# Attention with a gated output on eight cores: the builds, the gate and the projection in 64-row matmul tiles that fill two banks at once

## The chip, the cores and the metric

One Trainium2 chip. The same program runs on its 8 cores, each with its own quarter of one of the two batches; the cores do not speak to each other. The metric is the time of the slowest core in microseconds.

## The reference

```python
x = L0_attn_x                                   # [2, 8192, 1024]
xn = _layernorm(x)
s = attn_ref(xn, ...)                           # 16 heads of 64
g = _silu(ffn_ref(xn, ...))
x = x + s * g

# attn_ref: h = layernorm(x) * scale + bias
c_q, c_kv = h @ w_down_q.T, h @ w_down_kv.T     # 512 wide
q, k = rope(c_q @ w_up_q.T), rope(c_kv @ w_up_k.T)
v = c_kv @ w_up_v.T
attn = softmax(q @ k.T / 8)
out = (attn @ v) @ w_out.T + residual           # residual = xn

# ffn_ref
result = x @ base_w.T + base_b
gating = softmax(x @ router_w.T + router_b)     # 8 experts
return result + 2 * einsum(x @ lora_A, lora_B, gating)
```

The sum of residual and product in `s * g` is split: g is kept, and e = x + xn * g is kept beside it, so that the output is (attn @ v) @ w_out.T * g + e.

## The kernel before

A core has 2048 queries and all 8192 keys of its batch. The heads are worked on two at a time, in eight groups (NG). All of it is written as one list of stages, ORDER, which each engine's program walks through, doing its own part of each stage. What stands in the list ahead is thus ahead in every engine's queue, and each engine works strictly in that order.

Phase 1 (`_phase1`) normalizes the rows, transposes them, computes the compressed rows c_kv (all 8192, also written to memory as ckv_h) and c_q, and builds keys and values of group 0. It uses `_build_job`.

The loops (`_steps`) are 2048 steps of 128 keys by 512 queries by two heads: group g of 256 steps, in it four query chunks c of 64 steps k. Step i has the exponential of the scores (`exp`, line 1163, on a tile of 128x1024), the scores of step i + 2 (`qk`, lines 671 and 673: one matmul for each head in half the rows of the array, into two banks, together), and at odd k the products of probabilities with values (`av`, line 693, eight matmuls in column tiles of 32) and with ones (line 702, the row sums) of two steps. Scores have four of the eight PSUM banks in two pairs (bank 2s and 2s + 1), products have banks 4 and 5; banks 6 and 7, called b0 and b1, are for everything else.

That is done in slots, one at each even k but 2 and 4. In groups 0 to 6, `_pulls` lays out for a slot what builds the keys, values and queries of the next group from ckv_h, and the gate of the feed-forward part: parts of two matmuls with 128 contraction rows (key `kp` line 626, query `qp` line 630, gate `u` line 743) or of eight for values (`v`, line 652), and single ones (rotation `rot` and `qrot`, line 644; router `lm`; transpose `gmt`). Two parts make one slot. Keys use b0, values, queries and gate b1. VectorE empties them: two rope products (lines 880, 882) and the add after the rotation (line 901), a copy for values (line 912), a multiply-add for the gate (line 1008). A gate tile of 128 rows comes in two halves of 512 columns, each with its exponential on ScalarE (`eu`, line 1183), the add of one, four reciprocals of 128 columns (line 1024), and four passes g, xn, xg, e, placed one a step behind the fill. At k = 4 the slot belongs to the denominators of the chunk before (`bc`, line 711, a fp32 product), whose copy, four reciprocals (line 941) and multiply follow on VectorE one a step.

In group 7 the slots hold the output projection, `pp` for the last four row tiles (seven of eight head pairs) and `po` for the others, three parts a slot (line 783), bank b0 for the first 512 columns and b1 for the second. A short tail (`pf`) adds the eighth head pair for the last four tiles.

Chunks of ckv_h and of the rope table come through rings of three buffers, loaded by SyncE (`kin`): table first, then chunk. `take` and `give` on TensorE wait for an emptied bank and signal a full one; `full` and `emptied` are the semaphores with counts from the list.

Of the kernel before, what the change touches and what calls it, by code (L numbers as in the profile page):

```python
# [17 lines left out]
NG = 8  # L18
# [90 lines left out]

def _number(order):  # L110

    for st in order:
        for key in (st, st[:-1]):
# [24 lines left out]

def _ffn_job(n):
    tt, what = divmod(n, 4)  # L140
    if what == 0:
        out = _parts(("lm", tt), "b1", 1)
# [4 lines left out]
    if what == 1:  # L147
        return _parts(("gmt", tt), "b1", 1)
    return _parts(("u", tt, what - 2), "b1", 9)


def _pulls(g):
# [4 lines left out]
    lo, hi = 64 * g // 7, 64 * (g + 1) // 7  # L157
    done = lo
    for ch in range(16):
        job = _build_job(g + 1, ch)  # L160
        job[0] = [("kin", 16 * g + ch + 2)] + job[0]
        if ch == 0 and g < 6:
            job[0] = [("wu", g + 2)] + job[0]
        out += job
        if done < lo + (hi - lo) * (ch + 1) // 16:
            out += _ffn_job(done)
            done += 1
        if len(out) % 2:
            out.append([])
    return [out[i] + out[i + 1] for i in range(0, len(out), 2)]  # L170
# [62 lines left out]
def _steps():  # L233
# [4 lines left out]
    last = "b0"  # L238

    def after(step, *stages):  # L240
        later.setdefault(step, []).extend(stages)

# [3 lines left out]
    for i in range(NT):  # L246
# [12 lines left out]
        if k == 4 and e:  # L259
            _use(("bc", e - 1), "b0" if last == "b1" else "b1")  # L260
            yield ("bc", e - 1)
            for p in range(4):
                after(i + 1 + p, ("rcp", e - 1, p))
            after(i + 5, ("aomul", e - 1))
            if g == NG - 1 and c:
                after(i + 6, ("po_ready", c - 1))
# [9 lines left out]
        if k % 2 == 0 and k not in (2, 4):  # L276
            if g < NG - 1:
                slots += 1
                while (size - len(pulls)) * 120 < size * slots:
                    for st in pulls.pop(0):  # L280
                        yield st
                        last = WHERE.get(st[:-1], last)
# [3 lines left out]
                        if st[0] == "u" and st[3] == 8:  # L286
                            for d, what in ((3, "eu"), (5, "es1"),
                                            (6, "rec0"), (7, "rec1"),
                                            (8, "rec2"), (9, "rec3"),
                                            (10, "g"), (11, "xn"),  # L290
                                            (12, "xg"), (13, "e")):
                                after(i + d, (what, st[1], st[2]))
            else:
                for part in queue[:3]:
                    last = WHERE[part[0][:-1]]
                    yield from part
                queue = queue[3:]
# [17 lines left out]
def _pp_parts():  # L315
# [3 lines left out]
    for tt in range(12, 16):  # L319
        for h in range(2):  # L320
            out += _parts(("pp", tt, h), f"b{h}", 7)
# [4 lines left out]
def _po_parts(n):  # L326
    out = []
    for j in range(4):
        tt = 4 * n + j
        for h in range(2):  # L330
            out += _parts(("po", tt, h), f"b{h}", 8)
# [15 lines left out]
def build_nc():  # L347
# [59 lines left out]
    ffn_loraB = T("ffn_loraB", [64, D], BF16)  # L407
# [3 lines left out]
    ffn_gm = T("ffn_gm", [128, 64], BF16)  # L411
    ffn_gt = T("ffn_gt", [64, 128], BF16)
# [37 lines left out]
    ffn_u = ar[:, 18432:18944]  # L450
    ffn_es = ar[:, 18944:19456]
    ffn_r = ar[:, 19456:19968]
    ffn_xn = ar[:, 19968:20480]
# [52 lines left out]
    names = (["ph0", "ph1", "wb0", "wb1", "g_cast", "v_beta", "a_pf", "pf", "p_add", "p_pe", "v_bn", "v_agg", "v_nm", "v_ws", "v_c",  # L506
# [50 lines left out]
    def tensor_program(pe):  # L557
# [5 lines left out]
        def give(key, i):  # L563
            i.then_inc(full(key)[0], 1)

        for st in ORDER:
# [43 lines left out]
            elif kind in ("kp", "qp"):  # L610
# [23 lines left out]
                if p == 3:  # L634
                    give(key, i)
# [803 lines left out]
```

## Time and profile before

| | |
|---|---|
| median of 3 runs | 2339.21 us (2336.45 to 2339.54) |
| the profiled execution | 2337.78 us |
| its span, slowest core | 2336.2 us (all cores 2325.6 to 2336.2) |
| TensorE matmul busy | 2191.0 us, 94% |
| weight loads busy | 765.6 us, 33% |
| VectorE busy | 1013.0 us, 43% |
| ScalarE busy | 2114.4 us, 91% |
| GpSimd busy | 103.3 us, 4% |
| moved | 216 MB, mean 92 GB/s |

Busy time counts from an instruction's start to its end. Engines start the next instruction before the last one has left the pipeline, so means of one instruction and distances of starts differ, and a busy share is not how much of an engine's rate is used. Line numbers are those of the kernel before.

### The profile page before, as it was taken

To read this page: it belongs to the slowest core of one execution; us is meant where nothing else is said; L and a number is where in the kernel's file an instruction comes from. 1 tells how busy PE (TensorE), PEld (TensorE's weight loads), DVE (VectorE), ACT (ScalarE), POOL (GpSimd) and SP (SyncE) were. 2 spreads that over 40 slices of the span, in tenths; PEclk is the share of its full clock that TensorE was granted. 3 is DMA by queue.
4 is the path that set the end of the run, shared out by engine and by line. 5 is a ranking of instruction groups with operands and counts; after the bars stand their busy time and mean duration, and the time that the engine had idled before them with its cause. 6 is when DMAs were issued, how large, how long until landed. Compare 5 with 4: busy or idle time off the path is not lost.

```text
span 2336.2 us, 52955 instructions; the slowest of 8 cores (2325.6 to 2336.2 us)
## 1 busy us (share of the span) xinstructions
PE 2191.0 (94%) x21232; PEld 765.6 (33%) x21232; DVE 1013.0 (43%) x1696; ACT 2114.4 (91%) x2293; POOL 103.3 (4%) x164
## 2 busy tenths in 40 slices
PE   3999799999999999999999999999999999989996
PEld 3455333333333323233333233333333333322222
DVE  4579334444344344443354435443444444432223
ACT  1557499999999999999999999999999999989996
POOL 1000100000000000000000000000000000000000
PEclk9999999999999999999999999999999999999998
DMA  8468542222122312222232212221222122162332
GB/s 272 144 207 269 142 107 67 84 62 64 62 80 66 96 41 88 76 57 71 71 103 66 60 54 85 71 69 44 93 67 75 45 82 84 29 185 71 98 89 101
DMA packets 131946, 216.06 MB, mean 92 GB/s; under 512 B 23072, under 2 KB 88096, under 8 KB 129664
## 3 DMA queue, kind: packets, MB, share of 16 engines
q1 hardware_dynamic: 103008, 165.22, 23.1%
q0 software_dynamic: 28704, 47.46, 7.1%
q8 instruction: 179, 2.93, 0.5%
q14 instruction: 55, 0.45, 0.1%
HBM read 178.73 MB, written 41.42 MB: 94 GB/s over the span
## 4 chain that ended last, share of the span: by engine, by line
ACT 53%; PE 36%; DVE 5%; DMA 3%; issue 3%; SPq 0%; DVEq 0%; POOL 0%; ACTq 0%; POOLq 0%
ACT probs L1163 52%; PE ps L671 9%; PE ps L693 8%; PE ps L606 4%; PE ps L702 3%; PE ps L783 3%; PE ps L626 2%; PE ps L652 2%; PE ps L711 1%; DMA arena<-xb 1%; DVE st_bn L825 1%; PE ps L743 1%; DVE rec_sb L941 1%; PE ps L592 1%; PE ps L580 1%
## 5 line engine op out<-in xcount | busy, mean ns | idle before, releaser
L1163 ACT ACTIVATE probs<-ps 128x1024 bf16<-128x1024 f32 x2048 | 1959.1, 1031 | 67.1 <-PE ps L673 50.9
L671 PE MATMUL ps<-qt_d,arena 64*128 64x512 bf16 x1024 | 394.4, 385 | 29.8 <-ACT probs L1163 28.8
L671 PE MATMUL ps<-qt_d,k 64*128 64x512 bf16 x1024 | 395.3, 386 | 20.3 <-ACT probs L1163 19.2
L702 PE MATMUL ps<-probs,ones 128*32 128x512 bf16 x4096 | 400.1, 380 | 0.0
L673 PE MATMUL ps<-qt_d,k 64*128 64x512 bf16 x1024 | 396.8, 388 | 0.0
L673 PE MATMUL ps<-qt_d,arena 64*128 64x512 bf16 x1024 | 396.2, 387 | 0.0
L693 PE MATMUL ps<-probs,v 128*32 128x512 bf16 x4096 | 316.8, 386 | 0.0
L693 PE MATMUL ps<-probs,arena 128*32 128x512 bf16 x4096 | 316.1, 385 | 0.7 <-ACT probs L1163 0.7
L880 DVE TENSOR_TENSOR ab_buf<-ps,trig_r 128x512 bf16<-128x512 f32 x160 | 110.2, 689 | 351.0 <-PE ps L626 264.1
L671 PEld LDWEIGHTS ps<-qt_d,arena 64*128 64x128 bf16 x1024 | 94.5, 92 | 410.4 <-issue 399.9
L671 PEld LDWEIGHTS ps<-qt_d,k 64*128 64x128 bf16 x1024 | 94.5, 92 | 390.3 <-issue 376.1
L652 PE MATMUL ps<-wu_d,ckv_in 128*128 128x128 bf16 x2048 | 159.8, 221 | 17.5 <-DVE qt_d L901 17.1
L626 PE MATMUL ps<-ckv_in,wu_d 128*128 128x512 bf16 x512 | 154.7, 384 | 9.0 <-DVE k L901 4.6
L606 PE MATMUL ps<-arena 128*128 128x512 bf16 x640 | 153.9, 389 | 0.8 <-DVE arena L869 0.8
L702 PEld LDWEIGHTS ps<-probs,ones 128*32 128x32 bf16 x4096 | 110.4, 97 | 112.1 <-issue 1.5
L652 PEld LDWEIGHTS ps<-wu_d,ckv_in 128*128 128x128 bf16 x2048 | 118.8, 98 | 77.5 <-issue 71.3
L1008 DVE SCALAR_TENSOR_TENSOR arena<-ps,st_d,ffn_bias 128x512 f32<-128x512 f32 x32 | 24.0, 751 | 217.6 <-PE ps L752 217.6
L1024 DVE RECIPROCAL arena<-arena 128x128 f32<-128x128 f32 x128 | 111.2, 917 | 2.6
L941 DVE RECIPROCAL rec_sb<-rec_sb 128x128 f32<-128x128 f32 x124 | 109.7, 922 | 2.5
L882 DVE TENSOR_TENSOR ab_buf<-ps,trig_r 128x512 bf16<-128x512 f32 x160 | 108.8, 680 | 0.0
L693 PEld LDWEIGHTS ps<-probs,v 128*32 128x32 bf16 x4096 | 62.0, 94 | 120.5 <-issue 120.5
L1142 ACT ACTIVATE ckv_in<-ps,vecs 128x512 bf16<-128x512 f32 x64 | 43.9, 686 | 63.4 <-PE ps L606 63.4
(113 smaller groups left out, 1678.3 us busy)
## 6 DMA issues: line engine op xcount, KB each, us to landing
ckv_in<-ckv_h SPq DMA_DIRECT2D x112, 512.0 KB, 3.9
arena<-xb SPq DMA_DIRECT2D x80, 512.0 KB, 7.2
trig_r<-trig SPq DMA_DIRECT2D x128, 256.0 KB, 2.7
ge_h<-arena POOLq DMA_DIRECT2D x64, 256.0 KB, 3.4
k<-ge_h SPq DMA_DIRECT2D x12, 1024.0 KB, 6.0
ckv_h<-ckv_in POOLq DMA_DIRECT2D x16, 512.0 KB, 6.8
out<-arena POOLq DMA_DIRECT2D x12, 512.0 KB, 6.8
xnt_h<-arena POOLq DMA_DIRECT2D x4, 1024.0 KB, 8.7
```

The source lines that it names most:

```text
L606: i = pe.matmul(psum(st), w(k)[:, 128 * m:128 * (m + 1)], xhT(cc)[:, 512 * k:512 * (k + 1)], start=(k == 0), stop=(k == 7))
L626: i = pe.matmul(psum(key), wu(g, 0, p), ckv_chunk(g, ch)[:, 512 * p:512 * (p + 1)], start=(p == 0), stop=(p == 3))
L652: i = pe.matmul(psum(key)[:, 128 * j:128 * (j + 1)], ckv_chunk(g, ch)[:, 512 * k + 128 * j: 512 * k + 128 * (j + 1)], wu(g, 1, k), start=( ...
L671: pe.matmul(bank(2 * s), k_res(g)[0:64, 128 * k:128 * (k + 1)], qt(g, 0, 64, c), start=True, stop=True)
L673: pe.matmul(bank(2 * s + 1), k_res(g)[64:128, 128 * k:128 * (k + 1)], qt(g, 64, 128, c), start=True, stop=True).then_inc(SEM[f"s_full{s}"], 1)
L693: pe.matmul(bank(4)[32 * q:32 * (q + 1), :], v_res(g)[:, 128 * (k + t) + 32 * q: 128 * (k + t) + 32 * (q + 1)], prob(2 * j + t, q // 2), s ...
L702: i = pe.matmul(bank(5)[q:q + 32, :], ones[:, :], prob(2 * j + t, h), start=(k == 0), stop=(k == NK - 2))
L880: v.tensor_tensor(ab(q, 0), psum(key), trig(g, ch, 0), ALU.mult)
L882: v.tensor_tensor(ab(q, 1), psum(key), trig(g, ch, 1), ALU.mult).then_inc(emptied(key)[0], 1)
L941: link(v.reciprocal(rec_sb[:, o], rec_sb[:, o]))
L1024: link(v.reciprocal(ffn_r[:, o], ffn_r[:, o]))
L1163: a.activation(probs[:, 1024 * (i % R):1024 * (i % R + 1)], score(i), AF.Exp, scale=0.125)._wait_ge(SEM[f"s_full{s}"], i // 2 + 1).then_in ...
```

## The change

Six things are changed; phase 1, the scores and the products are as they were.

- Keys, queries, rotations, gate and projection (`kp2`, `qp2`, `rot2`, `qrot2`, `u2`, `po2`, `pp2`) are each computed for two banks together: two chunks of 512 rows, or the two column halves. A contraction of 128 rows becomes two of 64, in the upper and the lower half of the array. In the first half of a fill the upper rows go to the first bank and the lower to the second; in the second half they are crossed, behind a wait on the semaphore `half`. A slot holds four such matmuls (two for a rotation, six in one of eight gate parts).
- Order: per pair of chunks four key slots, four value slots (b0, then b1), an empty slot ("gap"), two rotation slots; for the first two pairs four query slots, a gap and two rotation slots more; then at most one job of the gate. One entry per slot, 124 slots a group (k = 4 is used too). The denominator product takes b0 in the next gap.
- The gate's exponential, add and the eight reciprocals are for all 1024 columns; the reciprocals stand one a step from i + 6 to i + 13, the last passes to i + 21.
- In group 7 a slot has one part, and two where k is a multiple of 8; the sum of projection and e is one pass of 1024 columns.
- SyncE loads the chunk first, then the table.
- The low-rank weights and the transposed gate factors stand in both halves of the partitions (one more load, one more small VectorE instruction per tile).

```diff
+PAIRS = {"kp2": "kp", "qp2": "qp", "rot2": "rot", "qrot2": "qrot"}
+def _fills(st):
+    if st[0] in PAIRS:
+        return [(PAIRS[st[0]], st[1], st[2] + q) for q in range(2)]
+    if st[0] in ("u2", "po2", "pp2"):
+        return [(st[0][:-1], st[1], q) for q in range(2)]
+    return [st, st[:-1]]
...
+SLOTS = {"kp2": (4, 4), "qp2": (4, 4), "rot2": (1, 1), "qrot2": (1, 1),
+         "u2": (9, 8), "po2": (8, 8), "pp2": (7, 7)}
+def _double(kind, key):
+    for slot, fill in enumerate(_fills((kind,) + key)):
+        _use(fill, f"b{slot}")
+    out = []
+    for half, n in enumerate(SLOTS[kind]):
+        cuts = list(range(0, max(n, 2) - 1, 2)) + [n]
+        out += [[(kind,) + key + (half, lo, hi)]
+                for lo, hi in zip(cuts, cuts[1:])]
+    return out
...
+def _build_pair(g, ch):
+    out = _double("kp2", (g, ch))
+    for q in range(2):
+        v = _parts(("v", g, ch + q), f"b{q}", 4)
+        out += [v[0] + v[1], v[2] + v[3]]
+    out += [[("gap",)]] + _double("rot2", (g, ch))
+    if ch < 4:
+        out += _double("qp2", (g, ch)) + [[("gap",)]]
+        out += _double("qrot2", (g, ch))
+    return out
...
-    for ch in range(16):
-        job = _build_job(g + 1, ch)
-        job[0] = [("kin", 16 * g + ch + 2)] + job[0]
...
+    for pair in range(8):
+        job = _build_pair(g + 1, 2 * pair)
+        job[0] = [("kin", 16 * g + 2 * pair + 2)] + job[0]
+        job[6] = [("kin", 16 * g + 2 * pair + 3)] + job[6]
...
+        n = 8 * g + pair
+        for j in range(6 * n // 7, 6 * (n + 1) // 7):
+            out += _ffn_job(j)
+    return out
...
-        if k % 2 == 0 and k not in (2, 4):
+        if k % 2 == 0 and k != 2:
...
-                while (size - len(pulls)) * 120 < size * slots:
+                while (size - len(pulls)) * 124 < size * slots:
...
+                        if st[0] == "u2" and _filled(st):
+                            tt = st[1]
+                            after(i + 3, ("eu", tt))
+                            after(i + 5, ("es1", tt))
+                            for q in range(8):
+                                after(i + 6 + q, ("rec", tt, q))
+                            for h in range(2):
+                                for d, what in ((14, "g"), (16, "xn"),
+                                                (18, "xg"), (20, "e")):
+                                    after(i + d + h, (what, tt, h))
             else:
-                for part in queue[:3]:
...
+                if pending is not None and not (
+                        queue and queue[0][0][2:4] != (0, 0)):
+                    yield from bc(i)
+                else:
+                    n = 2 if k % 8 == 0 else 1
+                    for part in queue[:n]:
+                        yield from part
+                    queue = queue[n:]
...
+        def row_tiles(st, operands):
+            keys = _fills(st)
+            half, lo, hi = st[-3:]
+            if half and not lo:
+                pe.wait_ge(SEM["half"], halves[0])
+            for p in range(lo, hi):
+                for t in range(2):
+                    q = t ^ half
+                    w, x = operands(p, slice(64 * t, 64 * t + 64), q)
+                    last = p == SLOTS[st[0]][half] - 1
+                    i = pe.matmul(psum(keys[q]), w, x,
+                                  start=(half == 0 and p == 0),
+                                  stop=(half == 1 and last))
+                    if last and half:
+                        give(keys[q], i)
+                    elif last:
+                        i.then_inc(SEM["half"], 1)
+                        halves[0] += 1
...
+            elif kind in ("kp2", "qp2"):
+                _, g, ch, half, lo, hi = st
+                if half == 0 and lo == 0:
+                    for q, key in enumerate(_fills(st)):
+                        take(key)
...
             elif kind == "eu":
-                _, tt, h = st
-                a.wait_ge(*emptied(("u", tt, h)))
-                a.activation(ffn_es, ffn_u, AF.Exp,
+                for h in range(2):
+                    a.wait_ge(*emptied(("u", st[1], h)))
+                a.activation(ffn_r, ffn_u, AF.Exp,
                              scale=-1.0).then_inc(SEM["a_eu"], 1)
```

## Rows read from the trace of the kernel before

**Rows 1.** Cores view: span, mean granted TensorE clock of the slowest core
```profile
core 5: 2336.2 us, clock 0.988
```

**Rows 2.** Page, part 1: busy us, share of span, instructions
```profile
PE 2191.0 (94%) x21232; PEld 765.6 (33%) x21232; DVE 1013.0 (43%) x1696; ACT 2114.4 (91%) x2293; POOL 103.3 (4%) x164
```

**Rows 3.** Grouped instructions, whole run: count | busy, mean ns | idle before
```profile
L1163 ACT ACTIVATE probs<-ps 128x1024 bf16<-128x1024 f32 x2048 | 1959.1, 1031 | 67.1 <-PE ps L673 50.9
...
L1024 DVE RECIPROCAL arena<-arena 128x128 f32<-128x128 f32 x128 | 111.2, 917 | 2.6
...
L1176 ACT ACTIVATE ffn_s<-ffn_s 128x8 f32<-128x8 f32 x16 | 4.8, 301 | 1.5 <-DVE ffn_s L981 1.5
```

**Rows 4.** Timeline, ScalarE, around a gate exponential: start, us, instruction, count
```profile
615.51 0.63 ACT L1183 ACTIVATE arena<-arena 128x512 f32<-128x512 f32 x1
616.03 2.85 ACT L1163 ACTIVATE probs<-ps 128x1024 bf16<-128x1024 f32 x3
...
618.74 6.73 ACT L1163 ACTIVATE probs<-ps 128x1024 bf16<-128x1024 f32 x7
```

**Rows 5.** Stretches: length, busy by engine (instructions), clock, DMA
```profile
275.10:531.20 256.10, 242.03 (x2467) 79.14 (x2468) 96.68 (x159) 245.36 (x266) 8.60 (x15) 0.98 0.36 90
531.20:779.30 248.10, 241.69 (x2465) 79.17 (x2457) 107.02 (x175) 245.01 (x266) 10.85 (x19) 1.00 0.25 75
...
2041.30:2313.50 272.20, 249.85 (x2298) 73.50 (x2300) 74.66 (x105) 252.33 (x256) 8.01 (x15) 0.99 0.36 110
```

**Rows 6.** Timeline, TensorE, one pair of steps with a value slot
```profile
299.05 0.39 PE L671 MATMUL ps<-qt_d,k 64*128 64x512 bf16 x1
...
299.37 0.62 PE L693 MATMUL ps<-probs,v 128*32 128x512 bf16 x8
299.81 0.39 PE L702 MATMUL ps<-probs,ones 128*32 128x512 bf16 x4
300.13 0.39 PE L671 MATMUL ps<-qt_d,k 64*128 64x512 bf16 x1
...
300.46 0.62 PE L652 MATMUL ps<-wu_d,ckv_in 128*128 128x128 bf16 x8
301.01 0.39 PE L671 MATMUL ps<-qt_d,k 64*128 64x512 bf16 x1
```

**Rows 7.** Timeline, TensorE, the first two score groups
```profile
274.72 0.37 PE L671 MATMUL ps<-qt_d,k 64*128 64x512 bf16 x1 [1.01 <-DVE k L901]
...
274.95 0.37 PE L671 MATMUL ps<-qt_d,k 64*128 64x512 bf16 x1
```

**Rows 8.** Waits of TensorE, whole run: us, times, longest
```profile
PE ps L671 <- ACT probs L1163: 48.0, 141, 1.0
...
PE ps L652 <- DVE qt_d L901: 17.1, 10, 3.1
...
PE ps L783 <- DMA v<-attn_h: 7.9, 1, 7.9
PE ps L630 <- DMA wu_d<-w_uq_t: 7.8, 1, 7.8
```

**Rows 9.** Timeline, TensorE, last steps, empty build slots
```profile
2311.09 0.37 PE L671 MATMUL ps<-qt_d,arena 64*128 64x512 bf16 x1 [0.36 <-ACT probs L1163]
...
2312.92 0.37 PE L671 MATMUL ps<-qt_d,arena 64*128 64x512 bf16 x1 [0.36 <-ACT probs L1163]
```

**Rows 10.** Timeline, a key slot and the rope products after it
```profile
629.27 0.61 PE L626 MATMUL ps<-ckv_in,wu_d 128*128 128x512 bf16 x2
...
630.05 0.69 DVE L880 TENSOR_TENSOR ab_buf<-ps,trig_r 128x512 bf16<-128x512 f32 x1 [1.57 <-PE ps L626]
...
630.66 0.68 DVE L882 TENSOR_TENSOR ab_buf<-ps,trig_r 128x512 bf16<-128x512 f32 x1
```

**Rows 11.** Timeline, TensorE, a denominator product in its slot
```profile
660.02 1.12 PE L711 MATMUL ps<-den_sb,csumt 128*128 128x512 f32 x2
661.08 0.39 PE L671 MATMUL ps<-qt_d,arena 64*128 64x512 bf16 x1
```

More of the change, by code:

```diff
@@ L259, in _steps @@
         if k == 4 and e:
[L260 to L266, printed above, removed]
+            pending = e - 1
         if i == 7 * 256:
@@ L285, in _steps @@
                             after(i + 5, ("gat", st[1]))
[L286 to L292, printed above, removed]
-            else:
-                for part in queue[:3]:
-                    last = WHERE[part[0][:-1]]
-                    yield from part
-                queue = queue[3:]
+                        if st[0] == "u2" and _filled(st):
[8 more added lines that the diff above has]
+                                    after(i + d + h, (what, tt, h))
+            else:
+                if pending is not None and not (
+                        queue and queue[0][0][2:4] != (0, 0)):
+                    yield from bc(i)
+                else:
[3 more added lines that the diff above has]
+                    queue = queue[n:]
         for st in later.pop(i, ()):
@@ new lines, in vector_program @@
+                v.wait_ge(SEM[f"gei{tt % 2}"], 16 * (tt // 2 + 1))
+                if tt >= 2:
+                    v.wait_ge(SEM[f"outd{tt % 2}"], 16 * (tt // 2))
+                if tt:
+                    v.wait_ge(SEM["v_out"], tt)
+                for h, key in enumerate(_fills(st)):
+                    c = slice(512 * h, 512 * (h + 1))
+                    v.wait_ge(*full(key))
+                    v.tensor_tensor(po_t[:, c], psum(key), ge[:, c],
+                                    ALU.mult).then_inc(emptied(key)[0], 1)
@@ L1067, in vector_program @@
+                for key in _fills(st):
+                    v.wait_ge(*emptied(key))
+                v.tensor_tensor(po_out(tt), po_t, ge[:, 1024:2048],
                                 ALU.add).then_inc(SEM["v_out"], 1)
-            elif kind == "pp" and st[3] == 6:
-                _, tt, h, _ = st
-                key = st[:3]
+            elif kind == "pp2" and _filled(st):
+                tt = st[1]
                 ge = ge_in(tt)
-                v.wait_ge(*full(key))
-                if h == 0:
-                    v.wait_ge(SEM[f"gep{tt}"], 16)
-                if tt == 12 and h == 0:
+                v.wait_ge(SEM[f"gep{tt}"], 16)
+                if tt == 12:
@@ L1084, in vector_program @@
+                for key in _fills(st):
+                    v.wait_ge(*emptied(key))
+                e = ge[:, 1024:2048]
                 v.tensor_tensor(e, po_t, e, ALU.add).then_inc(SEM["pf"], 1)
```

364 lines of the change are left out of this document (193 added, 171 removed).

## The prediction

> **What bounds the kernel now.** I read the spans of the cores first, then the engines' busy shares, the stretches, the grouped instructions, a few microseconds of timeline, and last the waits. The cores lie within 0.5% of each other, and the granted clock is 0.988, so TensorE is at 2.4 GHz nearly all the time [rows 1]. Both TensorE (94%) and ScalarE (91%) look full [rows 2], and that is the first trap. The 2048 wide exponentials are listed with a mean of 1031 ns [rows 3], but that is latency: where ScalarE has caught up on work, three of them start within 618.74 - 616.03 = 2.71 us [rows 4], which is 0.903 us each. A pair of score steps therefore costs ScalarE 1.81 us. The loops take more: the seven groups with builds last from 275.1 to 2041.3 us, 1766.2 us for 896 pairs, 1.97 us each; the quietest group shown needs 248.1/128 = 1.94 [rows 5].
>
> TensorE's own sequence explains that figure. In the stretch around 300 us [rows 6] the starts give: scores to probability products 0.32, those to the row sums 0.44, sums to scores 0.32, scores to the build slot 0.33, the slot itself (8 value matmuls) 0.55: 1.96 us, with no wait. One pass of 512 columns is 0.22, so each of the four places where the shape of the matmuls changes costs about 0.1. Two score groups in a row, of one shape, start 274.95 - 274.72 = 0.23 apart although they load other weights [rows 7]: there the 0.1 is gone. In the whole run the score matmuls waited only 48.0 us for exponentials [rows 8]. **TensorE's shape changes bound the loops; ScalarE stands only 0.15 us per pair behind.**
>
> **The change part by part.** *Fills in the shape of the scores.* A slot of a key or query build was 0.54 (two passes and two changes); now it is four half-row matmuls, two at a time in two banks, of the scores' shape. By [rows 7] I take no change on either side: 0.43, and the pair is 0.22 + 0.43 + 0.32 + 0.44 + 0.32 = 1.73 us instead of 1.94. The bounds are 1.73 (no change at all) and 1.94 (both remain). I take the lower, as the row with the same two shapes in sequence lies there. In the seven groups this concerns 224 key slots, 56 query slots, 140 rotation slots and 128 gate slots, 548 in all, and 120 slot parts in the last group: raw TensorE time saved 668 x 0.2 = 134 us. Not all of it comes out, since ScalarE is next.
>
> A rule of the Trainium skill speaks against this. TensorE: Matmul & The Clock Gate, Part 3 (measured speedup) says that four 32-row tiles together gave 3.07 times, not 4 times, the speed of single ones. Were two tiles likewise to run a third slower than one pass, each part would need 0.14 more, the pair 1.87, and the sum below would grow by some 25 us; an estimate from that page. The score groups, two such tiles, start 0.23 apart here [rows 7], so the trace disagrees.
>
> *The new floor.* Directly after a lag ScalarE makes a pair in 1.81 [rows 4]. With an empty slot in the last steps the score groups that wait for an exponential start 2312.92 - 2311.09 = 1.83 apart [rows 9], since the loop of exponential, scores, products has its own length. I take 1.82 for every pair whose TensorE time is shorter. TensorE is ahead by at most about 0.3 us (it waits 0.36 in these rows); a stall of up to that is free once, then the lead must be rebuilt.
>
> *Value slots* keep the old shape: 224 x 1.96 = 439.0 us. They come four in a row.
>
> *The wait that the change adds.* A value build follows directly on the key build and takes bank b0, which VectorE must first have emptied; before, the two used different banks. For a key slot that starts at 629.27 the rope products start at 630.05 and 630.66, the second ends at 631.34 [rows 10]: 2.07 after the slot's start, and 0.1 for signal and restart (my estimate) gives 2.2. Both banks are now full at once and b0 is emptied first, so this holds. TensorE stands, and with it the next scores and ScalarE. Last key slot of each pair of chunks: 56 x (2.2 - 0.3 lead) = 106.4 us. After a rotation both banks are wanted: two adds, 2.1, with a whole lead behind it: nothing.
>
> *The other slots:* 896 - 224 - 56 = 616 x 1.82 = 1121.1 us. Sum of the pairs 1666.5 us.
>
> *Denominator product* (the two-pass one of L711): its slot takes 661.08 - 660.02 = 1.06 [rows 11], its pair 2.46. It moves from a slot of its own to the gap after a value run, where the lead is used up: 27 x (2.46 - 1.82) = 17 us.
>
> *Gate exponential.* Was 32 of 512 columns, each delaying the next wide one by 616.03 - 615.51 = 0.52 [rows 4], 16.6 us; now 16 of 1024 at 0.90, 14.4 us. The router's small ones stay, 16 x 0.3 = 5 us [rows 3].
>
> *VectorE.* Total work is nearly unchanged, but the gate's is bunched: 8 reciprocals of 0.92 [rows 3] = 7.4, then the add 0.8 and eight passes of 0.61 (the distance of the rope starts, [rows 10]) = 13 us in 22 steps of about 20 us, with 5 us of rope, rotation and value copies of the same chunks between them in order. Alone it just fits: I take 1 us of stall for 10 of the 16 tiles. Where a denominator chain (four reciprocals, two passes, 5 us) falls into the same stretch, which 27 chains in 70 gaps do for about six of the tiles, 3 us each: 28 us together. The evacuation of the two gate banks before the next key build adds 16 x 0.25 = 4. The lower bound is 0, the upper is in the second rival.
>
> *DMA waits.* The first build waits 7.8 us for weights [rows 8]; its first step still needs them: 9 us with the cold clock behind it. Each ring load is still issued at least five slots (9 us) ahead. SyncE's table load now waits behind the chunk load, not ahead of it; so its wait, up to query rotation, blocks only itself.
>
> Seven groups: 1666.5 + 17 + 14.4 + 5 + 9 + 28 + 4 = **1744 us** against 1766.2.
>
> *Last group.* Was 272.2 us [rows 5], with three passes to a slot. Now one part (two passes' worth) a slot, two at every fourth: 128 x 1.82 = 233.0. The wait of 7.9 us for the attention rows [rows 8] stays: 9 with the cold clock. Three double slots join the end of one tile to the start of the next, where both banks are wanted at once: 3 x 1.8 = 5.4. Tile ends, doubles and denominator products 5. **252 us.** The queue now ends only with the last steps, not 6 us earlier; the last output load from po_out lands before it is wanted, barely.
>
> Phase 1 (275.1) and the tail (2336.2 - 2313.5 = 22.7) are untouched. Span: 275.1 + 1744 + 252 + 22.7 = 2294 us, 42 below 2336.2. The run of that profile took 2337.8, and the median of the three is 2339.2, 3.0 above the span: **2297 us**, 1.8% faster.
>
> **The rivals.** *Stalls are covered (faster still).* The VectorE stalls (28) vanish in the lead and the denominator product hides (17): 2297 - 45 = 2252 us. For it: in the whole run value slots waited only 17.1 us for VectorE [rows 8]. Against it: four value slots in a row leave no lead.
>
> *VectorE's order becomes the bound (slower).* Place: the rotation and key slots behind the gate's eight reciprocals, with two banks to be emptied one after the other before anything goes on. For it: already now such a wait reached 3.1 us, on a mean of 1.7 [rows 8]. Price: 16 gate and 28 denominator chains at 2.4 each, 106 us in place of 32: 2371 us. It decides from (42 + 32)/44 = 1.7 us a chain. Against it: VectorE is 43% busy [rows 2]. The Trainium skill, TensorEngine Tiling (Array Packing), PSUM Bottleneck, says that tiling speeds up TensorE but not the emptying of its banks. By that rule it is this case that comes, and no row of before shows two banks filled together.
>
> *No change of shape is saved.* If the 0.1 belongs to the change of source and bank and not of shape, slots keep 1.94. Then the new waits add up on a bound TensorE: 56 x 0.26 = 15, 96 slots that shared a build and now stand alone x 0.2 = 19, VectorE 20, last group 5: 2339 + 59 = 2398 us. Against it stand [rows 7], and the 0.44 of [rows 6], two passes without a break.
>
> **How the numbers follow.** Forecast 0.56 (2275 to 2330), covered stalls 0.22, VectorE 0.14, no saving 0.08. Range 2235 to 2360: below it the floor of 1.81 in every pair as well as all stalls covered, above it the slower rivals' greater part. About 0.2% (4.7 us) is what a measurement tells from no change. Faster: the first two less 0.01, 0.77; same 0.05, out of the VectorE case's mild end; slower 0.18.
>
> **What would show it.** A key fill between two score groups with 0.22 + 0.43 in starts and no 0.1; pairs of 1.81 to 1.83 where builds are half-row, 1.96 in value slots; a wait of the value builds for the rope product (L882 before), about 0.5 us each, 56 times; the seven group stretches at 249 us on average, the last at 252. It is wrong if half-row slots still take 0.54, if the matmuls' waits for VectorE exceed some 75 us in the loops, or if the last group stays near 272.

## The result and the profile after

| | before | after |
|---|---|---|
| median | 2339.4 us | **2364.5 us** (2362.9 to 2366.9, 4 runs) |
| ratio | | **1.011 [1.009, 1.013]** |
| span of the profiled core | 2336.2 us | 2365.3 us |
| phase 1 | 275.1 us | 277.0 us |
| seven groups with builds | 1766.2 us | 1795.4 us |
| last group | 272.2 us | 267.9 us |
| tail | 22.7 us | 25.0 us |

Times that are compared, here and below, are those of executions in which no die ran at a lower granted clock than the other.

The changed kernel is 1.1% slower. The forecast was 2297 us and faster, so its sign was wrong, and 2364.5 lies above the range of 2235 to 2360.

The cores view of the kernel after, slowest core, answers to [rows 1]:

```profile
core 5: 2365.3 us, clock 0.981
```

Part 4 of the page of the kernel before (the chain that ended last, by engine):

```profile
ACT 53%; PE 36%; DVE 5%; DMA 3%; issue 3%; SPq 0%; DVEq 0%; POOL 0%; ACTq 0%; POOLq 0%
```

The page of the kernel after, parts 1, 4 and 5 (5: count | busy us, mean ns of one | idle time before and what ended it), answers to [rows 2, 3]:

```profile
PE 2143.3 (91%) x22436; PEld 785.0 (33%) x22436; DVE 1001.4 (42%) x1680; ACT 2092.5 (88%) x2277; POOL 103.8 (4%) x165
...
PE 51%; ACT 24%; DVE 12%; issue 7%; DMA 3%; SPq 1%; DVEq 0%; POOL 0%; ACTq 0%; POOLq 0%
...
L1281 ACT ACTIVATE probs<-ps 128x1024 bf16<-128x1024 f32 x2048 | 1936.4, 1042 | 108.7 <-PE ps L783 91.0
...
L762 PE MATMUL ps<-wu_d,ckv_in 128*128 128x128 bf16 x2048 | 158.0, 220 | 22.0 <-DVE ab_buf L923 14.0
...
L1138 DVE RECIPROCAL arena<-arena 128x128 f32<-128x128 f32 x128 | 110.5, 912 | 1.4
```

None of the three main engines got busier. TensorE lost 48 us of busy time, ScalarE 22, VectorE does much the same 1000 us, and yet the span grew: both TensorE and ScalarE stand more. ScalarE's idle time ahead of the wide exponential that scores ended went from 50.9 [rows 3] to 91.0 us. VectorE holds 12% of the chain that ended last, 5% before, at 42% of busy time (43% before).

The stretches of the kernel after (length, busy us of TensorE, its weight loads, VectorE, ScalarE and GpSimd with instructions, granted clock, DMA share, GB/s), phase 1, group 0, groups 1 to 6, the last group and the tail, answer to [rows 5]:

```profile
0.00:277.00 277.00, 228.17 (x1608) 133.31 (x1608) 180.08 (x373) 136.53 (x180) 27.59 (x36) 0.98 0.64 204
277.00:544.30 267.30, 238.71 (x2586) 81.62 (x2584) 97.32 (x158) 244.49 (x263) 9.83 (x18) 0.96 0.33 85
544.30:2072.40 1528.10, 1428.95 (x15674) 493.71 (x15672) 634.82 (x1035) 1466.36 (x1578) 52.63 (x92) 0.99 0.22 68
2072.40:2340.30 267.90, 239.97 (x2546) 74.52 (x2546) 75.37 (x96) 242.87 (x258) 9.45 (x17) 0.98 0.36 112
2340.30:2365.30 25.00, 7.48 (x38) 1.90 (x27) 13.84 (x18) 2.26 (x4) 4.32 (x4) 0.57 0.28 106
```

Next I looked at whether the slot does what was forecast. TensorE's timeline of the kernel after (start us, length, instruction, wait before it), three key slots and the first value slot, answers to [rows 6, 7]:

```profile
624.60 0.39 PE L781 MATMUL ps<-qt_d,arena 64*128 64x512 bf16 x1
...
624.83 0.59 PE L640 MATMUL ps<-ckv_in,wu_d 64*128 64x512 bf16 x4
625.26 0.38 PE L781 MATMUL ps<-qt_d,arena 64*128 64x512 bf16 x1
...
625.57 0.61 PE L803 MATMUL ps<-probs,arena 128*32 128x512 bf16 x8
626.01 0.39 PE L812 MATMUL ps<-probs,ones 128*32 128x512 bf16 x4
626.33 0.39 PE L781 MATMUL ps<-qt_d,arena 64*128 64x512 bf16 x1
...
628.20 0.39 PE L781 MATMUL ps<-qt_d,arena 64*128 64x512 bf16 x1
...
628.42 0.59 PE L640 MATMUL ps<-ckv_in,wu_d 64*128 64x512 bf16 x4
...
630.03 0.39 PE L781 MATMUL ps<-qt_d,arena 64*128 64x512 bf16 x1
...
630.66 0.61 PE L762 MATMUL ps<-wu_d,ckv_in 128*128 128x128 bf16 x8 [0.24 <-DVE ab_buf L923]
...
632.28 0.39 PE L781 MATMUL ps<-qt_d,arena 64*128 64x512 bf16 x1
```

It does: 0.23 from the scores to the slot and 0.43 for the slot, with no 0.1 on either side. The pair from 624.60 to 626.33 takes 1.73 us; a later one, from 628.20 to 630.03, takes 1.83, since ScalarE is the limit again. The value slot then waits for the second rope product (L923), and its pair takes 632.28 - 630.03 = 2.25 us, where [rows 6] had 1.96.

So I sorted the 896 pairs of the seven groups by what their slot holds, each pair measured from score start to score start, and took for each class what lies above 1.83 us a pair (896 x 1.83 = 1639.7):

| slots (pairs before, after) | above 1.83 before | after |
|---|---|---|
| all half-row or 128-row builds (547, 568) | 54 us | 69 us |
| - ordinary ones (507) | | 23.9, mean 1.88 |
| - first key slots (50, 14 of them with a gate exponential) | | 16.9 + 13.3, means 2.30, 2.78 |
| - slots with two entries (11) | | 14.7, mean 3.17 |
| values (224, 224) | 41.7 | 43.5 |
| denominator product (27, 27) | 17.0 | 19.1 |
| empty (97, 76) | 5.9 | 13.2 |
| start (1, 1) | 7.8 | 11.2 |
| sum | 126 | 156 |

**At most 54 us could be had from a faster build slot, and ordinary slots gave back some 30 of them. First key slots, slots with two entries, empty slots and the start took more than that.** Value pairs lie above 1.83 by their own shape changes in both kernels; in the loops their waits for VectorE went from 9.2 to 14.0 us (the 17.1 of [rows 8] is for the whole run).

The waits of TensorE in the loops (a stretch from 277 to 2340 us; us in total, times, longest), the two longest for VectorE in the kernel before:

```profile
PE ps L652 <- DVE qt_d L901: 9.2, 6, 3.1
...
PE ps L626 <- DVE arena L901: 2.5, 1, 2.5
```

The kernel after, answer to [rows 8]:

```profile
PE ps L762 <- DVE ab_buf L923: 14.0, 56, 0.6
...
PE ps L640 <- DVE k L941: 9.9, 5, 4.5
...
PE ps L803 <- DVE den_sb L1041: 9.1, 8, 1.2
PE ps L640 <- DVE arena L1125: 8.1, 15, 1.8
...
PE ps L640 <- DVE arena L1180: 6.0, 7, 1.6
```

All its waits for VectorE in that stretch sum to 73.5 us, 124 of them. In the kernel before it is 14.3 us, 12 of them, when the two waits in the tail, which begins there at 2313.5, are left out. All such sums below end with the loops of their kernel. The longest single ones are for the add after a rotation (L941): 3.12 and 4.50 us, both at the first key slot of a pair of chunks. The longer one, in the timeline of the kernel after:

```profile
1220.41 0.38 PE L640 MATMUL ps<-ab_buf,mrott 64*128 64x512 bf16 x2
1220.69 0.69 DVE L1166 TENSOR_TENSOR arena<-arena 128x512 f32<-128x512 f32 x1
1221.30 0.95 DVE L1052 RECIPROCAL rec_sb<-rec_sb 128x128 f32<-128x128 f32 x1
...
1222.35 0.69 DVE L1166 TENSOR_TENSOR arena<-arena 128x512 f32<-128x512 f32 x1
1222.96 0.94 DVE L1052 RECIPROCAL rec_sb<-rec_sb 128x128 f32<-128x128 f32 x1
...
1223.82 1.22 DVE L941 TENSOR_TENSOR k<-ps,ab_buf 128x512 bf16<-128x512 f32 x2
1224.96 0.94 DVE L1052 RECIPROCAL rec_sb<-rec_sb 128x128 f32<-128x128 f32 x1
...
1225.30 1.04 PE L640 MATMUL ps<-ckv_in,wu_d 64*128 64x512 bf16 x4 [4.50 <-DVE k L941]
...
1226.80 1.02 ACT L1281 ACTIVATE probs<-ps 128x1024 bf16<-128x1024 f32 x1 [5.16 <-PE ps L783]
```

The rotation has filled both banks by about 1220.8. The add that empties them stands in VectorE's queue behind two passes of the gate (L1166) and two reciprocals of the denominators (L1052), and starts at 1223.82. TensorE wants both banks for the next key slot and stands 4.50 us, the next scores with it, and ScalarE 5.16.

### The profile page after: what moved, and what is told of

Read it like the earlier page. It is cut to its first block, busy times and chain, and to the rows that moved or that the text cites. A ratio compares the mean times of both kernels' runs of the same rounds, so it can differ in the third digit from the quotient of the medians.

```text
span 2365.3 us, 55469 instructions; the slowest of 8 cores (2350.5 to 2365.3 us)
## 1 busy us (share of the span) xinstructions
PE 2143.3 (91%) x22436; PEld 785.0 (33%) x22436; DVE 1001.4 (42%) x1680; ACT 2092.5 (88%) x2277; POOL 103.8 (4%) x165
## 4 chain that ended last, share of the span: by engine, by line
PE 51%; ACT 24%; DVE 12%; issue 7%; DMA 3%; SPq 1%; DVEq 0%; POOL 0%; ACTq 0%; POOLq 0%
ACT probs L1281 23%; PE ps L781 14%; PE ps L803 13%; PE ps L640 10%; PE ps L812 5%; PE ps L689 4%; DVE ab_buf L923 2%; DVE arena L1138 2%; PE ps L762 2%; DMA arena<-xb 2%; DVE rec_sb L1052 1%; PE ps L821 1%; DVE st_bn L955 1%; ACT arena L1301 1%; DVE ab_buf L922 1%
## 5 line engine op out<-in xcount | busy, mean ns | idle before, releaser
L1281 ACT ACTIVATE probs<-ps 128x1024 bf16<-128x1024 f32 x2048 | 1936.4, 1042 | 108.7 <-PE ps L783 91.0
L781 PE MATMUL ps<-qt_d,k 64*128 64x512 bf16 x1024 | 392.9, 384 | 28.3 <-ACT probs L1281 20.5
L762 PE MATMUL ps<-wu_d,ckv_in 128*128 128x128 bf16 x2048 | 158.0, 220 | 22.0 <-DVE ab_buf L923 14.0
L640 PE MATMUL ps<-ckv_in,wu_d 64*128 64x512 bf16 x896 | 138.7, 388 | 38.2 <-DMA wu_d<-w_uq_t 11.4
L762 PEld LDWEIGHTS ps<-wu_d,ckv_in 128*128 128x128 bf16 x2048 | 118.4, 98 | 83.5 <-issue 77.4
L1052 DVE RECIPROCAL rec_sb<-rec_sb 128x128 f32<-128x128 f32 x124 | 110.0, 922 | 2.1
L803 PEld LDWEIGHTS ps<-probs,arena 128*32 128x32 bf16 x4096 | 62.1, 94 | 142.3 <-issue 142.3
L1125 DVE SCALAR_TENSOR_TENSOR arena<-ps,st_d,ffn_bias 128x512 f32<-128x512 f32 x32 | 22.6, 746 | 203.6 <-PE ps L640 203.6
L923 DVE TENSOR_TENSOR ab_buf<-ps,trig_r 128x512 bf16<-128x512 f32 x160 | 108.7, 679 | 0.0
```

Of the source, the lines that this page charges most:

```text
L640: i = pe.matmul(psum(keys[q]), w, x, start=(half == 0 and p == 0), stop=(half == 1 and last))
L762: i = pe.matmul(psum(key)[:, 128 * j:128 * (j + 1)], ckv_chunk(g, ch)[:, 512 * k + 128 * j: 512 * k + 128 * (j + 1)], wu(g, 1, k), start=( ...
L781: pe.matmul(bank(2 * s), k_res(g)[0:64, 128 * k:128 * (k + 1)], qt(g, 0, 64, c), start=True, stop=True)
L803: pe.matmul(bank(4)[32 * q:32 * (q + 1), :], v_res(g)[:, 128 * (k + t) + 32 * q: 128 * (k + t) + 32 * (q + 1)], prob(2 * j + t, q // 2), s ...
L923: v.tensor_tensor(ab(q, 1), psum(key), trig(g, ch, 1), ALU.mult).then_inc(emptied(key)[0], 1)
L1052: link(v.reciprocal(rec_sb[:, o], rec_sb[:, o]))
```

## The experiments

Every time is a median; those of the kernel before lie mostly between 2337 and 2343 us. Versions 2, 9, 10 and 11 rest on two times each, which are given singly; 2 and 10 have no interval. In experiments 1, 2, 3, 5, 10 and 12 the time fell between those of the two theories; there neither holds as it was written, and the text goes by the sizes measured.

**1. The shape undone.** Everything else of the change stays; a contraction of 128 rows is one matmul again, one bank after the other, both signalled at the end.

```diff
             for p in range(lo, hi):
-                for t in range(2):
-                    q = t ^ half
-                    w, x = operands(p, slice(64 * t, 64 * t + 64), q)
+                rows = slice(0, 64 if st[0] == "u2" and p == 8 else 128)
+                w, x = operands(p, rows, half)
```

> The order, the bank pairs and the gate of the changed kernel, but every key, query, rotation, gate and projection fill goes through matmuls of 128 contraction rows again (two to a slot, one bank after the other); both banks are still declared full only at the end of the fill. Theory A (the missing shape change is worth 0.2 us a slot, and other parts of the change ate the gain): key slots go back from 1.83 us (1.73 where TensorE is behind) to 1.94, some 540 slots by 0.11 to 0.2: 2364 + 60 to 95, about 2440 us. Theory B (the shape is worth nothing where ScalarE is the floor): 2365 to 2375 us.

2389.1 us (2388.6 to 2389.4), ratio 1.021 [1.019, 1.023]. Ordinary build pairs go back to a mean of 1.95. Value pairs go to 1.96, and the waits for VectorE in the loops from 73.5 to 47.5 us: slower key slots give VectorE more time before the first value slot. The shape is worth 25 us in the changed kernel with these waits taken off: the forecast's mechanism holds, and the loss comes from what came with it.

**2. The shape and the common signal undone.** As 1, and each bank is signalled when it is full, so that VectorE empties the first while TensorE fills the second.

```diff
-                if half and p == n - 1:
-                    give(keys[1], i)
-                if half and p == max(n - 2, 0) and n > 1:
-                    give(keys[0], i)
+                if p == n - 1:
+                    give(keys[half], i)
...
-            elif kind in ("kp2", "qp2") and _filled(st):
-                for q, key in enumerate(_fills(st)):
-                    rope(key, q)
+            elif kind in ("kp2", "qp2") and st[-1] == 4:
+                rope(_fills(st)[st[-3]], st[-3])
```

> As the run before it, but each bank of a key, query or rotation fill is declared full when it is, so that VectorE does the first bank's rope products two slots earlier. Theory A (filling two banks at once costs the waits of the value builds and first key slots for VectorE, 26 us in the first value slots and as much in the first key slots): 30 to 45 us less than the run before it, near 2400 us. Theory B (the waits come from VectorE's in-order work for gate and denominators, whoever fills the banks): within 10 us of the run before it.

2367.0 and 2369.0 us. Signalling two banks at once costs about 21 us, nearly what the shape brings, and the waits for VectorE fall from 47.5 to 28.8 us. Value pairs, 1.95 here and 1.96 in version 1, are no part of it. This price holds for fills of 128-row matmuls; in half-row ones both banks are full only at the end, so no run has them apart. Left is the rest of the change, above all the new order of slots and of the gate's work, some 28 us above the kernel before.

**3. and 4. Without the gate's work,** in the changed kernel and in the one before: the gate's wide exponential and its reciprocals are left out.

```diff
-                a.activation(ffn_r, ffn_u, AF.Exp,
-                             scale=-1.0).then_inc(SEM["a_eu"], 1)
+                pass
...
-                o = slice(128 * p, 128 * (p + 1))
-                link(v.reciprocal(ffn_r[:, o], ffn_r[:, o]))
```

> The changed kernel without the gate's exponential on ScalarE and without its reciprocals on VectorE (they are left out; the add of one reads the gate's sum instead). Theory A (the bunched gate chain eats the gain): the chain costs here 16 x 1.2 us of ScalarE and some 30 us of stalls, 2364 - 50 = 2315 us, and clearly more is gained than by the same in the kernel before. Theory B (the bank waits eat it, the gate hardly matters): 2345 us.

> The kernel before, with the same left out (gate exponential and reciprocals). Both theories: TensorE is the bound there and has its 1.94 us a pair whatever the gate does, so only the stalls around 981, 1050 and 1305 us go: 2339 - 15 = 2324 us. If it gains as much as the changed kernel does, the bunching of the gate is not the cause.

2334.4 us, ratio 0.996 [0.992, 1.000], and 2321.2 us, ratio 0.992 [0.990, 0.994]. These instructions cost 30 us in the changed kernel and 18 in the one before: the same work, 12 us dearer. Even without them, the changed kernel's waits for VectorE in the loops still sum to 57.4 us: more than the gate's share is in them.

**5. The empty slot moved** from behind the values to between keys and values, so that the first value slot no longer follows directly on a fill of both banks.

```diff
-    out = _double("kp2", (g, ch))
+    out = _double("kp2", (g, ch)) + [[("gap",)]]
...
-    out += [[("gap",)]] + _double("rot2", (g, ch))
+    out += _double("rot2", (g, ch))
...
-        job[6] = [("kin", 16 * g + 2 * pair + 3)] + job[6]
+        job[7] = [("kin", 16 * g + 2 * pair + 3)] + job[7]
```

> The changed kernel with the empty slot of each pair of chunks moved from behind the value slots to between the key fill and the first value slot (the chunk's load is issued one slot later with it). Theory A (the value build that wants bank b0 right behind a fill of both banks makes the long first value slot, 2.24 us against 1.96): these 56 slots fall to 1.96 or less and 15 to 20 us go, 2346 us. Theory B (VectorE's queue is what is late, and the wait only moves to the rotation, which now follows the values directly): 2360 to 2370 us.

2357.9 us, ratio 1.007 [1.004, 1.009]: 7 us less. The waits of TensorE in its loops show why not more:

```profile
PE ps L640 <- DVE v L1023: 12.0, 5, 3.3
PE ps L821 <- DVE ab_buf L923: 10.4, 27, 0.9
...
PE ps L640 <- DVE arena L1023: 9.7, 6, 3.4
```

The 56 waits of L762 for L923 are gone. But the denominator product (L821) sits in the moved slot and now waits 27 times for the same rope products, and rotations, which want both banks directly behind the values, wait up to 3.4 us for the value copies (L1023) that stand behind the gate's work. All waits for VectorE: 70.0 us. The wait moved.

**6. The gate's work spread.** Reciprocals and last passes stand one at every third step (the last tile as it was).

```diff
+                            w = 1 if tt == 15 else 3
                             for q in range(8):
-                                after(i + 6 + q, ("rec", tt, q))
+                                after(i + 6 + w * q, ("rec", tt, q))
```

> The changed kernel with the gate's eight reciprocals and eight last passes on VectorE three steps apart instead of one (the last tile keeps the old distance, as the last group's first loads wait for it). Nothing is left out. Theory A (their bunching makes TensorE wait at rotation and first key slots): the first key slots behind gate and router jobs lose most of what they have over 1.83 us, 15 to 20 us go, 2347 us. Theory B (VectorE is not late for it): 2360 to 2368 us.

2342.5 us, ratio 1.001 [1.000, 1.002]: 22 us less, by an edit that takes away no work. It is level with the kernel before.

**7. All 128 slots used** in the groups with builds, so that fewer hold two entries.

```diff
-        if k % 2 == 0 and k != 2:
+        if k % 2 == 0 and (k != 2 or g < NG - 1):
...
-                while (size - len(pulls)) * 124 < size * slots:
+                while (size - len(pulls)) * 128 < size * slots:
```

> The changed kernel with the slot at k = 2 used too in the groups with builds, 128 slots instead of 124, so that eight or so of the eleven slots that held two entries (3.17 us on average against 1.83) hold one. Theory A (two entries in one slot cost a wait for both banks in full, 1.3 us each): 10 us go, 2354 us. Theory B (the step k = 2 carries two products of probabilities already, and a fill there costs as much as it saves): 2364 us.

2365.9 us, ratio 1.010 [1.006, 1.013]: no gain. Slots with two entries drop from 11 to 3, but value pairs rise from 2.02 to 2.06 and first key slots without a gate exponential from 2.30 to 2.51; what they wait for in place of the old was not followed. My count of 14.7 us for these slots is thus no price that can be had by itself.

**8. and 9. The three together, and 5 and 6 alone together.**

> The three together: gap between keys and values, gate spread, 128 slots. If the three causes are separate, 18 + 18 + 10 = 46 us go, 2318 us, which is below the kernel before (2340). If they are one and the same wait counted three times, it stays above 2340 us.

> The changed kernel with the gap moved and the gate spread, but 124 slots. Apart they gave 5 and 21 us, and the 128 slots nothing. Theory A (each stall hides behind another one, so that what is left of one shows when the other goes): well below 2364 - 26 = 2338 us, about 2325 us, and 128 slots give the rest. Theory B (they add up, and the 128 slots bring the remaining 20 us only in company): 2338 us.

2317.8 us (2316.6 to 2320.3), ratio 0.990 [0.988, 0.992], and 2319.9 and 2320.8 us, ratio 0.992 [0.989, 0.995]. **Apart the two edits gave 7 and 22 us, together 44**: with one of them alone, part of its gain went into a wait that the other removes. The 128 slots add nothing that can be measured. Waits of TensorE in the loops of the version with the two edits:

```profile
PE ps L823 <- DVE ab_buf L925: 10.2, 27, 0.7
PE ps L642 <- DVE arena L1127: 8.0, 15, 1.8
PE ps L642 <- DVE arena L1182: 6.0, 7, 1.6
```

For a rotation's add two waits at a key slot are left, 1.75 and 2.40 us; all for VectorE sum to 38.7 us, against 73.5.

**10. The shape undone in version 8,** with the edit of 1.

> The combined version (gap moved, gate spread, 128 slots; 2318 us) with its fills in matmuls of 128 contraction rows again, both banks declared full at the end. In the changed kernel the same step back cost 25 us. Theory A (the shape's gain was in part eaten by VectorE's waits, and comes out once these are gone): 40 us or more, 2358 us or above. Theory B (what the shape gives is set by ScalarE's floor of 1.83 us alone and is the same in both): 25 us, 2343 us.

2353.2 and 2355.0 us: 36 above version 8. The shape is worth more where nothing else stands (36 against 25). TensorE's timeline of this version, two key slots in 128-row matmuls:

```profile
621.04 0.39 PE L780 MATMUL ps<-qt_d,arena 64*128 64x512 bf16 x1
...
622.12 0.39 PE L780 MATMUL ps<-qt_d,arena 64*128 64x512 bf16 x1
...
622.45 0.60 PE L639 MATMUL ps<-ckv_in,wu_d 128*128 128x512 bf16 x2
622.99 0.39 PE L780 MATMUL ps<-qt_d,arena 64*128 64x512 bf16 x1
```

The slot is 0.33 + 0.54 again, and the pair from 621.04 to 622.99 takes 1.95.

**11. The last group without joined tiles in version 8:** a slot takes two parts only where the second does not begin a tile.

```diff
-                    n = 2 if k % 8 == 0 else 1
+                    owed += k % 8 == 0
+                    n = 1
+                    if owed and len(queue) > 1 and (
+                            queue[1][0][2:4] != (0, 0)):
+                        n, owed = 2, owed - 1
```

> The combined version, and in the last group a double slot is put off by a slot where it would join the end of one row tile to the start of the next. Theory A (each of the joined slots, 3.9 to 4.1 us, waits for both banks in full): 6 to 8 us go, 2311 us. Theory B (the put-off parts only come out at the end of the chunk): 2318 us.

2316.4 and 2314.5 us, ratio 0.990 [0.987, 0.993]: 2 or 3 us, within what runs differ by.

**12. The kernel before with its gate spread.**

```diff
-                                            (6, "rec0"), (7, "rec1"),
-                                            (8, "rec2"), (9, "rec3"),
-                                            (10, "g"), (11, "xn"),
-                                            (12, "xg"), (13, "e")):
+                                            (6, "rec0"), (8, "rec1"),
+                                            (10, "rec2"), (12, "rec3"),
+                                            (14, "g"), (15, "xn"),
+                                            (16, "xg"), (17, "e")):
```

> The kernel before, only with the gate's four reciprocals per half two steps apart instead of one. Theory A (bunching hurts where fills hold two banks and where TensorE is no longer the bound; before, banks alternate): 0 to 5 us, 2335 to 2340 us. Theory B (the order of VectorE's work was a plain flaw of both kernels, and the combined version's gain has nothing to do with the shape): 15 us or more, below 2325 us.

2329.3 us (2325.8 to 2331.1), ratio 0.996 [0.994, 0.997]: 11 us, though its waits for VectorE were only 14.3 us and fell to 10.7. Some 4 us of it are another wait: TensorE stands 5.2 to 8.5 us for the attention rows at the start of the last group, by core, and 1.7 to 4.1 here (7.9 and 3.5 on the slowest cores); why was not tested. The change itself has 3.4 to 5.5 there. Half of the 22 us that spreading brings in the changed kernel was thus to be had without the change, if not all by the same way, and this is the kernel that the best version has to be held against.

**13. Shape and signal undone, gate spread** (2 with 6): what the order of slots costs by itself.

> The changed kernel with the shape of its fills and the banks' signals taken back (2367 us) and now the gate spread too: what is left of the change is the order of the slots, the 124 slots, the wide exponential and the last group's parts. Theory A (of the 28 us by which that run stays above the kernel before, the bunched gate is 15 to 20 and the doubled slots the rest): 2348 us. Theory B (the order of the slots itself costs, for fills of any shape): 2360 us or more.

2360.3 us, ratio 1.006 [1.002, 1.011]. Spreading brings 8 us here, and about 20 stay above the kernel before, 31 above that kernel with its own gate spread. Its first key slots have a mean of 2.37 (27 us above 1.83) and its two-entry slots lie 10 above. By the starts of the scores nearly all of the 20 us lie in the seven groups. How they divide between these two and the jobs that no longer share a slot stays open.

**14. and 15. The gate's exponential in halves,** in the changed kernel and in version 11.

```diff
-                            after(i + 3, ("eu", tt))
+                            after(i + 3, ("eu", tt, 0))
+                            after(i + 5, ("eu", tt, 1))
```

> The changed kernel with the gate's exponential in two halves of 512 columns again, two steps apart. Theory A (the wide one holds ScalarE 1.18 us at once, more than the two score tiles ready ahead of it can cover, and the slot beside it takes 2.78 us): 16 such slots lose 0.3 to 0.5 us each, 2357 to 2360 us. Theory B (what ScalarE gives to the gate is lost in any form, 0.52 us a half): 2364 to 2366 us.

> The combined version without joined tiles (2316 us) with the exponential in halves. Theory A: 5 us less, 2311 us. Theory B: the same, 2316 us.

2363.5 us (2360.0 to 2368.2), ratio 1.008 [1.003, 1.012]: no difference from one wide exponential. In version 11: **2313.2 us (2312.7 to 2313.6), ratio 0.984 [0.975, 0.993], the best version.** The interval is wide; by the medians it is 27 us, 1.2%, below the kernel before, and 16 below that kernel with its gate spread. Its page, part 1:

```profile
PE 2120.1 (92%) x22436; PEld 784.9 (34%) x22436; DVE 1002.1 (43%) x1680; ACT 2079.8 (90%) x2293; POOL 104.1 (5%) x165
```

## Why the prediction was wrong

The span was forecast at 2294 us and is 2365.3. The 71 us that miss: seven groups 51, last group 16, phase 1 and tail 4. Of the 51, the values are 10, the floor 6, the start and the denominator product 2 each. **The other 31 are the step that failed:** for what build and empty pairs take above the floor I had 51 us (VectorE's order 32, the exponentials of gate and router 19), and they hold 82 (69 and 13 in the table above).

*Right: the shape.* The slot is 0.43 and a pair 1.73 as forecast, and floor pairs take 1.83 (forecast 1.82, 6 us in the 616 pairs it was taken for). Undoing it costs 25 and 36 us (experiments 1, 10). The third rival, no change of shape saved, is refuted; the first, stalls that are covered, came out the other way.

*Right in time, wrong in cost: the wait that the change adds.* The value slot could start 2.2 us after the last key slot, I wrote; it started at 630.66 - 628.42 = 2.24. The wait itself I had at 0.5 us, and it was 0.25. But in the sum I took 0.3 of lead off it, which left 0.08 a case. There is no such lead: a value pair is bound by TensorE at 1.95, so the wait, 56 x 0.25 = 14.0 us, came out: first value pairs take 2.26, the others 1.95. Value pairs sum to 453.4 us, against 439.0.

*Wrong: one entry per slot.* Groups have 122 to 130 entries for 124 slots. I assumed that they fit. Eleven slots took two, with both banks wanted twice, for 14.7 us (experiment 7 shows that taking eight of them away brings nothing by itself).

*Wrong: VectorE.* I priced its order at 32 us, 28 of it for the bunched gate and its meetings with denominator chains, 4 for emptying the gate's banks before the next key build; 4.5 at the values and 5.4 at joined tiles stood elsewhere, 42 in all. The waits for VectorE sum to 73.5 us. For a rotation's add (L941) TensorE waits 26.1 us, for the copy of the row sums (L1041) 9.1, at the values (L923) 14.0, for the gate's banks at the first key slot behind a gate tile (L1125) 8.1 in 15 times where I had 4, at the projection (L1180, L1197) 8.2, for the rest 8. The waits at L1041 are the gate's bunch, which that copy stands behind: they fall to 2.6 when it is spread. What I had left out is that the change turns nearly every fill into one that needs both banks: an add that is late holds not its own bank's next user but every next user. The bunched gate costs 22 us (experiment 6; the kernel before gains 11 by the same edit), the common signal 21 (experiments 1, 2), the order about 20 (experiment 13), and against them stand the 25 of the shape. These prices hold in their own surroundings and don't add up: experiments 5 and 6 gave 29 apart and 44 together.

*Wrong: the last group,* 252 us forecast, 267.9 measured. Its 99 pairs with projection or denominators have a mean of 2.13 (2.26 before, in 89), where I had 1.82; the empty ones went from 1.85 to 2.02. The waits for emptied projection banks (L1180, 6.0 us, 7 times; L1197, 2.2 us, 3 times) account for a part, the wait for the attention rows, 5.5 us where 7.9 stood, for none; the rest was not separated. *Start:* 11.4 us for weights where 7.8 stood [rows 8].

*Left out: the lower granted clock* behind the waits for VectorE; I priced it beside two DMA waits alone. By the clock's records TensorE was at 1.2 GHz for 58.0 us of the loops, 30.7 before, so the longer stalls brought up to (58.0 - 30.7) / 2 = 14 us of slower matmuls with them.

**The second rival,** VectorE's order as the bound at 2371 us, came within 7 us. I had given it 0.14 and argued against it with VectorE's 43% of busy time. That share is still 42% in a kernel that it slows down: busy time says little on an engine that the others wait for one instruction at a time. The timeline above is the place that this rival named: a key slot behind reciprocals of gate and denominators. That its time came so near is in part luck. It had 106 us in chains of gate and denominators; all waits for VectorE are 73.5, most of them short, and values, last group and start, which it left as forecast, make up the difference. Nor were my signs met in full: I had put the limit of the waits at 75 us and the last group's at 272, and the time left the range below both.

The Trainium skill, TensorEngine Tiling (Array Packing), PSUM Bottleneck, says that tiling speeds up TensorE but not the emptying of its banks. That agrees with these runs: the key slot fell from 0.54 to 0.43, and a rope product on VectorE takes 0.69 us in both kernels. Its further advice is to use ScalarE as well for the emptying. ScalarE is 88 to 90% busy here and is the floor of the ordinary build pairs, so I would expect little of it; no run tried it.

## What to carry to other kernels

Where a faster engine has another one 0.1 us a step behind it, sum first what lies above that second floor (here 54 us in the builds): waits for VectorE of 0.6 us on average at 124 places, where 12 had been, took more than was won of it. A fill of several banks at once makes whoever empties them serve everybody, so price each job that stands between the fill and the emptying in that engine's queue, and give long chains on it (reciprocals here) room between them. Gains of such edits hide behind one another: try them together before one is dropped, and give the kernel before the same cures, or their gain is counted for the change.

## What the runs showed of the hardware

A long stall costs more than its length. In the kernel after, around a wait of 3.12 us that ended at 774.65 (columns as in the stretches above), TensorE comes back at the lower of its levels:

```profile
760.00:774.00 14.00, 10.88 (x118) 3.83 (x116) 13.37 (x20) 12.05 (x13) 2.14 (x4) 1.00 0.47 152
774.00:781.00 7.00, 6.35 (x42) 1.58 (x44) 1.95 (x3) 3.07 (x3) 0.54 (x1) 0.52 0.27 96
781.00:795.00 14.00, 13.54 (x158) 5.18 (x152) 3.87 (x6) 13.73 (x15) 0.00 (x0) 1.00 0.44 146
```

```profile
771.13 0.38 PE L781 MATMUL ps<-qt_d,arena 64*128 64x512 bf16 x1
...
784.27 0.39 PE L781 MATMUL ps<-qt_d,arena 64*128 64x512 bf16 x1
```

A clock of 0.52 is nearly all 1.2 GHz. From the scores at 771.13 to those at 784.27 four pairs of steps took 13.14 us, where four at 1.83 are 7.3: a wait of 3.1 us cost about 5.8. TensorE looks 91% busy in the middle stretch (6.35 of 7.00); ScalarE, busy 3.07 us of it, shows how little was done. Apart from the start of the loops (10.2 us in the kernel before, 17.1 in the other two), the time at 1.2 GHz is 20.5 us in the kernel before, 40.9 after, and 23.9 with the gate spread. So spreading got back up to (40.9 - 23.9) / 2 = 8.5 us of slower matmuls besides 17.5 us of waits for VectorE (73.5 to 56.0). Together they cover that edit's 22; the share of the clock is an upper bound.

One exponential of 1024 columns for the gate did no better than two of 512: 2364.5 against 2363.5 us, and 2315.4 against 2313.2 in version 11. The 2.2 us that I had counted for it don't show.
